# Two orders inside one step of a chunked state-space scan: the state copy ahead of the first tap, and a group's joins split around the next tile's carries

## The chip, the cores and the metric

One core of a Trainium2 chip runs the whole program. The metric is the device time of one execution in microseconds (us). The engines are TensorE (PE, its weight loads PEld), VectorE (DVE), ScalarE (ACT), GpSimd (POOL) and SyncE (SP), which only issues transfers here. TensorE's clock was granted at 0.99 of full speed over the profiled execution.

## The reference, cut to what matters

Two batch rows of 512 tokens by 512 features pass through a layer norm, a Mamba2 block and a small mixture-of-LoRA feed-forward. The Mamba2 block is nearly all of the time:

```
proj = hidden @ in_proj_w.T            # gate, (hs, B, C), dt
hBC  = silu(conv4(hBC) + conv_b)       # causal depthwise convolution, four taps
M    = (C B^T) * decay matrix          # within chunks of 128 tokens
y    = M X + C prev_states * exp(A_cs) + D * hs
xg   = y * silu(gate)
xr   = xg * rsqrt(mean(xg*xg over a group of 1024 channels) + EPS)
out  = xr * norm_weight @ out_proj_w.T
```

The state of a head after chunk c is the state after chunk c-1 times a decay, plus the input of chunk c.

## The kernel before

The 128 heads of a batch row are 64 tiles of two heads (128 channels by 512 tokens), and the rows are run one after the other. A tile passes through a software pipeline of steps. In step k the names stand for tiles k+4 to k-1: `tq` (its weights are rounded), `tp` (its `hs` projection into `bank_a`), `ta` (convolution, silu, gate projection into `bank_c`, decay matrix `m_t`), `tx` (transposed into `bank_c`, scaled to `x_dec` and `x_dt`), `tb` (states, outputs, gating) and `tc` (output projection into the four banks `acc`). Each engine has its own instruction order, written out by hand in its function `step`, and the engines meet at semaphores alone.

TensorE's order in a step is: `project_input(tb)` (L916, three chunk products, the first into `bank_c` and the other two into `bank_b`), `y_diag(tb)` (L927), the transposes of `tx` (L837), `project_state(tb)` (L936), `project_out(tc)` (L951 to L953), the gate projection of `ta` and the hs projection of `tp` (both L828). VectorE's order is: the carries of `tb` (L651, four small instructions that make states 1 and 2 out of state 0), then tap 1 of `ta`'s convolution (L610), the skip term (L690), tap 2, the decayed state term (L700), tap 3, the sum (L706), the gating (L713), a scan and a product for each of two heads (L668, L673) with the low half of y (L725) between them. `project_state` waits for the carries. They wait for ScalarE's copy of state 0 out of `bank_c` (L467, semaphore `state_first`) and for the other two products in `bank_b` (the second count of `state_pe`). The transposes overwrite `bank_c`, so that they too wait for the copy.

ScalarE begins a step with the first tap of `ta` (L447, semaphore `u0`, which VectorE's tap 1 waits for) and goes on with the state copy (L467) and the high half of the output weights (L471).

Eight tiles are a group of the last normalisation. After the group's last tile (`tc.g == 7`) its squares are summed (L961, L719, L358) and the four `acc` banks are scaled and added to `xacc` by four joins (L659, one for 128 tokens each, semaphore `group_done`). The next group's first output projection overwrites `acc[t]` and waits for join t alone. There are 16 groups; behind 14 of them another tile of the same batch row follows, and two end their row. Below, an offset such as +0.94 counts from the start of `project_input` of the same step.

Of the kernel before, what the change touches and what calls it, by code (L numbers as in the profile page):

```python
# [7 lines left out]
ACT = mybir.ActivationFunctionType  # L8
# [3 lines left out]
P = 128  # L12


def preln_mamba2_moe_kernel(nc, x_d, wmain_d, wbc_d, wdt_d, par_d, bcpar_d, head_d, wo_d,
# [10 lines left out]
    NB, NT = x_d.shape[0], x_d.shape[1]  # L26
# [3 lines left out]
    NTILE = wmain_d.shape[0]  # L30
# [13 lines left out]
    with ExitStack() as ctx:  # L44
# [43 lines left out]
        state = sb("state", [P, NS, P])  # L88
# [53 lines left out]
        bank_a, bank_b, bank_c, bank_d = psum("bank_a"), psum("bank_b"), psum("bank_c"), psum("bank_d")  # L142
# [47 lines left out]
        def done(eng, name, i, each=1, part=None):  # L190

            if i >= 0:
                eng.wait_ge(s[name], i * each + (part or each))
# [173 lines left out]
        def _(act):  # L367
            v = nc.scalar
# [3 lines left out]
            for b in range(NB):  # L372
# [84 lines left out]
                    return last  # L457

                def step(tq, tp, ta, tx, tb, tc):
                    if ta and ta.n >= 1:  # L460

                        done(act, "silu", ta.i - 1)
                        first_tap(ta)
                    if tb:

                        done(act, "state_pe", tb.i, 2, 1)
                        v.activation(state[:, 0, :], bank_c[:, 0:P], ACT.Copy).then_inc(s["state_first"], 1)  # L467

                        act.wait_ge(s[f"wo_in{tb.q}"], (tb.pair + 1) * 16)
                        done(act, "out_pe", tb.i - 2)  # L470
                        v.activation(wo_split[:, tb.q, 0], woraw[:, tb.q, :], ACT.Copy).then_inc(s["wo_hi"], 1)  # L471
                    if tx:

                        if tx.n == 0:
                            act.wait_ge(s["dt_tables"], b * 2 + 2)
                            act.wait_ge(s["dt_v"], b * 11 + 11)
                        done(act, "tr_pe", tx.i)
                        by_head(x_dec, decay, tx, NS).then_inc(s["x_dec_done"], 1)
                        by_head(x_dt, dt_tok, tx, NT).then_inc(s["x_dt_done"], 1)
                    if ta:  # L480

                        if ta.n < 2:

                            act.wait_ge(s["bc_g"], b * NG + (NG - 1 + ta.n))
                        else:
                            done(act, "y_skip", ta.i - 2)
                        done(act, "conv", ta.i, 3)
                        v.activation(hs[:, ta.q, :], u[:], ACT.Silu).then_inc(s["silu"], 1)
                    if tb:

                        done(act, "y_gated", tb.i)
                        v.activation(y_split[:, tb.q, 0], yg[:], ACT.Copy,  # L492
                                     scale=par[:, tb.n, NORMW:NORMW + 1]).then_inc(s["y_hi"], 1)

                        done(act, "sq_acc", tb.i - 1)
                        if tb.g == 0:
                            done(act, "ssq_pe", tb.group - 1)
                            v.activation(sqacc[:], yg[:], ACT.Square).then_inc(s["y_sq"], 1)
                        else:
                            v.activation(sq[:], yg[:], ACT.Square).then_inc(s["y_sq"], 1)  # L500
                    if ta:

                        done(act, "gate_pe", ta.i)
                        v.activation(sg[:, ta.q, :], bank_c[:], ACT.Silu).then_inc(s["sgate"], 1)  # L504
                    if tq and tq.n >= 2:

                        round_weights(tq)
# [18 lines left out]
        def _(dve):  # L526
            v = nc.vector
# [30 lines left out]
            for b in range(NB):  # L558
# [83 lines left out]
                def carry(tb, c):  # L642

                    if c == 1:
                        done(dve, "state_first", tb.i)
                        done(dve, "state_pe", tb.i, 2)
                    else:
                        done(dve, "state_done", tb.i, 2 * (NS - 1), 2 * (c - 1))
                    for i in range(2):
                        ch = slice(i * HD, (i + 1) * HD)  # L650
                        v.scalar_tensor_tensor(out=state[:, c, ch], in0=state[:, c - 1, ch],  # L651
                                               scalar=head_column(chunk_decay, tb, c, i),
                                               in1=bank_b[:, c * P + i * HD:c * P + (i + 1) * HD],
                                               op0=ALU.mult, op1=ALU.add).then_inc(s["state_done"], 1)

                def join_group(tiles):

                    for t in tiles:
                        v.scalar_tensor_tensor(out=xacc[:, b, t, :], in0=acc[t][:], scalar=rms[:, t:t + 1],  # L659
                                               in1=xacc[:, b, t, :], op0=ALU.mult, op1=ALU.add)\  # L660
                            .then_inc(s["group_done"], 1)
# [14 lines left out]
                def step(tq, tp, ta, tx, tb, tc):  # L676
                    conv = ta and ta.n >= 1
                    if ta and ta.n == 0:

                        dve.wait_ge(s["bc_g_done"], b * NG + NG)  # L680
                        dve.wait_ge(s["dt_done"], b * 3 + 3)
                    if tb:
                        carry(tb, 1)
                        carry(tb, 2)
                    if conv:
                        tap(ta, 1)
                    if tb:
                        done(dve, "ydiag_pe", tb.i)
                        done(dve, "y_gated", tb.i - 1)
                        v.scalar_tensor_tensor(out=y1[:], in0=hs[:, tb.q, :],  # L690
                                               scalar=par[:, tb.n, SKIP:SKIP + 1], in1=bank_d[:],
                                               op0=ALU.mult, op1=ALU.add).then_inc(s["y_skip"], 1)
                    if conv:
                        tap(ta, 2)
                    if tb:

                        done(dve, "yoff_pe", tb.i)
                        done(dve, "y_sum", tb.i - 1)
                        dve.wait_ge(s[f"sdo_in{tb.q}"], (tb.pair + 1) * 32)
                        v.tensor_tensor(y2[:], bank_b[:, P:T], sdo[:, tb.q, :], ALU.mult).then_inc(s["y_off"], 1)  # L700
                    if conv:
                        tap(ta, 3)
                    if tb:
                        done(dve, "y_off", tb.i)
                        done(dve, "y_skip", tb.i)
                        v.tensor_tensor(y1[:, P:T], y1[:, P:T], y2[:], ALU.add).then_inc(s["y_sum"], 1)  # L706

                        done(dve, "y_sum", tb.i)
                        done(dve, "sgate", tb.i)
                        done(dve, "y_hi", tb.i - 1)  # L710
                        done(dve, "y_sq", tb.i - 1)
                        done(dve, "y_lo", tb.i - 1)
                        v.tensor_tensor(yg[:], y1[:], sg[:, tb.q, :], ALU.mult).then_inc(s["y_gated"], 1)  # L713
                    if tc and not tb:

                        layernorm(b + 1, (NB - 1) - b)
                    if tc and tc.g == NG - 1:
                        done(dve, "ssq_pe", tc.group)
                        v.tensor_scalar(ms[:], bank_d[:, 0:NT], 1.0 / (NG * P), EPS, ALU.mult, ALU.add)\  # L719
                            .then_inc(s["ms_done"], 1)  # L720
                    if ta:
                        fall_off(ta, 0)
                    if tb:
                        done(dve, "y_hi", tb.i)
                        v.scalar_tensor_tensor(out=y_split[:, tb.q, 1], in0=yg[:],  # L725
                                               scalar=par[:, tb.n, NORMW:NORMW + 1],
                                               in1=y_split[:, tb.q, 0].bitcast(F32),
                                               op0=ALU.mult, op1=ALU.subtract).then_inc(s["y_lo"], 1)
                    if ta:
                        mix(ta, 0)  # L730
                        fall_off(ta, 1)
                        mix(ta, 1)
                    if tc and tc.g == NG - 1:
                        done(dve, "rms_done", tc.group)
                        done(dve, "out_pe", tc.i)
                        done(dve, "group_done", tc.group - 1, NT)
                        join_group(range(NT))
                steps(b, step)
                row_end(dve, b)

# [374 lines left out]
```

## Time and profile before

| | |
|---|---|
| median of 3 runs | 1713.2 us (1710.96 to 1713.94) |
| the profiled execution, its own time | 1708.61 us |
| its span from first to last instruction | 1706.7 us |
| TensorE matmuls busy | 1641.2 us, 96% of the span |
| VectorE busy | 1416.8 us, 83% |
| ScalarE busy | 1099.9 us, 64% |
| GpSimd busy | 684.3 us, 40% |

The profiled execution is some 4.6 us below the median of the runs. Busy shares are averages over two rows with a start, 64 like tiles and an end each, and say little about a single place. What a reader can time is one step, from one tile's `project_input` to the next one's.

### The profile page before, as it was taken

What the parts mean: (1) busy time and instruction counts of PE and PEld (TensorE: products, weight loads), DVE (VectorE), ACT (ScalarE), POOL (GpSimd) and SP (SyncE); (2) the same over time, 40 slices, a digit from 0 to 9 for tenths busy, and PEclk for the clock granted to TensorE, in tenths of its full rate; (3) what the DMA queues carried; (4) which work ended last, traced back from release to release, by engine and by line L of the source; (5) the groups of instructions that cost most, each with busy time, mean ns of one, the idle gap of its engine ahead of it and who ended that gap; (6) DMA issues with size and microseconds to landing.
All of it is one profiled execution on the core that took longest, in us unless ns stands there. A gap on an engine that the chain in (4) does not pass through costs nothing.

```text
span 1706.7 us, 29053 instructions
## 1 busy us (share of the span) xinstructions
PE 1641.2 (96%) x9720; PEld 1372.7 (80%) x9720; DVE 1416.8 (83%) x2400; ACT 1099.9 (64%) x2959; POOL 684.3 (40%) x424
## 2 busy tenths in 40 slices
PE   6989999999999999999788999999999999999977
PEld 5778888888888888887677888888888888888865
DVE  5888888888898889888678888888888888888885
ACT  4666666666667666766465666667666766666640
POOL 2324444344444444443323344434443444344330
PEclk9999999999999999999899999999999999999999
DMA  3344444444545444542124545444444444444311
GB/s 125 112 134 134 142 133 128 132 142 128 131 132 142 125 133 134 142 125 80 62 74 144 131 137 138 128 129 139 136 131 126 142 135 127 130 142 134 96 55 50
DMA packets 101507, 210.91 MB, mean 124 GB/s; under 512 B 13552, under 2 KB 30576, under 8 KB 101232
## 3 DMA queue, kind: packets, MB, share of 16 engines
q1 hardware_dynamic: 101360, 209.06, 42.0%
q8 instruction: 79, 1.29, 0.3%
q14 instruction: 68, 0.56, 0.1%
HBM read 205.87 MB, written 3.15 MB: 122 GB/s over the span
## 4 chain that ended last, share of the span: by engine, by line
PE 84%; DVE 11%; ACT 2%; issue 2%; DMA 0%; POOL 0%; POOLq 0%; DVEq 0%; ACTq 0%
PE bank_a L828 19%; PE bank_c L828 18%; PE acc L951 6%; PE acc L953 6%; PE acc L952 6%; PE bank_d L927 6%; PE bank_b L936 6%; PE bank_c L837 4%; PE acc L828 3%; PE bank_b L916 3%; DVE xacc L659 2%; DVE fall L668 2%; PE bank_c L916 1%; PE bank_b L828 1%; DVE state L651 1%
## 5 line engine op out<-in xcount | busy, mean ns | idle before, releaser
L331 POOL TENSOR_TENSOR wlo<-wraw,whi 128x1024 fp32r<-128x1024 f32 x128 | 304.3, 2377 | 803.0 <-PE bank_a L828 785.4
L668 DVE TENSOR_TENSOR_SCAN fall<-fade_row,ident 128x512 f32<-128x512 f32 x256 | 311.8, 1218 | 0.1
L610 DVE SCALAR_TENSOR_TENSOR u<-bank_a,par,u 128x511 f32<-128x511 f32 (+2 forms) x384 | 285.7, 744 | 0.3
L651 DVE SCALAR_TENSOR_TENSOR state<-state,chunk_decay,bank_b 128x64 f32<-128x64 f32 x512 | 121.0, 278 | 194.5 <-ACT state L467 189.8
L455 ACT ACTIVATE x_dec<-bank_c,decay 128x64 f32<-128x64 f32 x768 | 171.1, 322 | 95.8 <-PE bank_c L837 95.8
L455 ACT ACTIVATE x_dt<-bank_c,dt_tok 128x64 f32<-128x64 f32 x1024 | 227.6, 377 | 0.0
L828 PE MATMUL bank_a<-xhi,whi 128*128 128x512 f32 x544 | 213.3, 392 | 4.3 <-DVE y L624 4.3
L828 PE MATMUL bank_c<-xhi,whi 128*128 128x512 f32 x512 | 202.7, 396 | 11.3 <-ACT x_dt L455 11.3
L951 PE MATMUL acc<-wo_split,y_split 128*128 128x512 f32 x512 | 211.1, 412 | 1.7 <-DVE y_split L725 1.7
L828 PE MATMUL bank_a<-xhi,wlo 128*128 128x512 f32 x544 | 211.8, 389 | 0.0
L828 PE MATMUL bank_a<-xlo,whi 128*128 128x512 f32 x544 | 211.7, 389 | 0.0
L447 ACT ACTIVATE u<-bank_a,par 128x512 f32<-128x512 f32 x128 | 99.9, 780 | 158.0 <-PE bank_a L828 158.0
L828 PE MATMUL bank_c<-xlo,whi 128*128 128x512 f32 x512 | 200.7, 392 | 0.0
L828 PE MATMUL bank_c<-xhi,wlo 128*128 128x512 f32 x512 | 200.7, 392 | 0.0
L953 PE MATMUL acc<-wo_split,y_split 128*128 128x512 f32 x512 | 200.6, 392 | 0.0
L952 PE MATMUL acc<-wo_split,y_split 128*128 128x512 f32 x512 | 200.0, 391 | 0.0
L673 DVE TENSOR_TENSOR m_t<-fall,g_res 128x512 f32<-128x512 f32 x256 | 186.2, 728 | 4.5
L352 POOL TENSOR_TENSOR wo_split<-woraw,wo_split 128x512 fp32r<-128x512 f32 x128 | 165.7, 1294 | 9.9 <-ACT wo_split L471 9.9
L504 ACT ACTIVATE sg<-bank_c 128x512 f32<-128x512 f32 x128 | 76.6, 598 | 131.6 <-PE bank_c L828 131.5
L345 POOL TENSOR_TENSOR sqacc<-sqacc,sq 128x512 f32<-128x512 f32 x112 | 145.0, 1295 | 32.4 <-ACT sq L500 32.4
L927 PE MATMUL bank_d<-m_t,x_dt 128*64 128x128 f32 x2048 | 140.1, 279 | 0.0
L492 ACT ACTIVATE y_split<-yg,par 128x512 fp32r<-128x512 f32 x128 | 92.7, 724 | 71.9 <-DVE yg L713 71.9
(238 smaller groups left out, 3213.1 us busy)
## 6 DMA issues: line engine op xcount, KB each, us to landing
wraw<-in_wmain_dram SPq DMA_DIRECT2D x128, 512.0 KB, 4.0
fade_row<-fade_scratch SPq DMA_DIRECT2D x256, 256.0 KB, 4.3
woraw<-in_wo_dram SPq DMA_DIRECT2D x128, 256.0 KB, 3.0
sdo<-exp_acs_scratch SPq DMA_DIRECT2D x256, 96.0 KB, 4.1
wraw<-in_wbc_dram SPq DMA_DIRECT2D x16, 512.0 KB, 3.5
xacc<-in_x_dram SPq DMA_DIRECT2D x2, 1024.0 KB, 6.4
out_dram<-xacc SPq DMA_DIRECT2D x8, 256.0 KB, 2.0
c_res<-in_wbase_dram SPq DMA_DIRECT2D x1, 1024.0 KB, 5.5
```

What stands on the lines that cost most here:

```text
L331: v.tensor_tensor(wlo[:, tp.q].rearrange("p a k c -> p (a k c)"), wraw[:, tp.q, :], whi[:, tp.q].rearrange("p a k c -> p (a k c)").bitcast ...
L345: v.tensor_tensor(sqacc[:], sqacc[:], sq[:], ALU.add).then_inc(s["sq_acc"], 1)
L352: v.tensor_tensor(wo_split[:, tb.q, 1], woraw[:, tb.q, :], wo_split[:, tb.q, 0].bitcast(F32), ALU.subtract).then_inc(s["wo_lo"], 1)
L455: last = v.activation(out[:, c, ch], bank_c[:, c * P + i * HD:c * P + (i + 1) * HD], ACT.Copy, scale=head_column(table, tile, c, i))
L610: v.scalar_tensor_tensor(out=u[:, lag:T], in0=bank_a[:, 0:T - lag], scalar=hp[:, TAP3 - lag:TAP3 - lag + 1], in1=u[:, lag:T], op0=ALU.mult ...
L668: v.tensor_tensor_scan(fall[:, i], fade_row[:, ta.q, i], ident4[:], 0.0, ALU.mult, ALU.add)\
L673: v.tensor_tensor(m_t[:, ta.q, i], chunks(fall[:, i]), g_res[:, ta.g], ALU.mult)\
L828: last = v.matmul(out, a(k), c(k), start=start and k == 0 and j == 0, stop=stop and k == KC - 1 and j == 2)
L927: last = v.matmul(bank_d[i * HD:(i + 1) * HD, c * P:(c + 1) * P], x_dt[:, c, i * HD:(i + 1) * HD], m_t[:, tb.q, i, c, :], start=True, stop ...
L951: v.matmul(acc[t][:], yhi[:, tok], wohi, start=tc.g == 0, stop=False)
L952: v.matmul(acc[t][:], yhi[:, tok], wolo, start=False, stop=False)
L953: last = v.matmul(acc[t][:], ylo[:, tok], wohi, start=False, stop=tc.g == NG - 1)
```

## The change

On ScalarE the state copy goes to the head of the step, ahead of the first tap. On VectorE two of a group's four joins (tokens 0 to 255) stay at the end of the group's last step, and the other two go into the next step, behind that tile's carries and ahead of its tap 1. The last group of a batch row keeps all four together.

```
                 def step(tq, tp, ta, tx, tb, tc):
+                    if tb:
+                        done(act, "state_pe", tb.i, 2, 1)
+                        v.activation(state[:, 0, :], bank_c[:, 0:P], ACT.Copy).then_inc(s["state_first"], 1)
                     if ta and ta.n >= 1:
                         done(act, "silu", ta.i - 1)
                         first_tap(ta)
                     if tb:
-                        done(act, "state_pe", tb.i, 2, 1)
-                        v.activation(state[:, 0, :], bank_c[:, 0:P], ACT.Copy).then_inc(s["state_first"], 1)
                         act.wait_ge(s[f"wo_in{tb.q}"], (tb.pair + 1) * 16)
...
                     if tb:
                         carry(tb, 1)
                         carry(tb, 2)
+                    if tc and tc.g == 0 and tc.n:
+                        join_group(range(NT // 2, NT))
                     if conv:
                         tap(ta, 1)
...
                         done(dve, "group_done", tc.group - 1, NT)
-                        join_group(range(NT))
+                        join_group(range(NT if tc.n == NTILE - 1 else NT // 2))
```

VectorE at a group's end, before the change. `xacc` is the join's target, `state` the carries' and `u` the taps'.

```order
L668 SCALAR_TENSOR_TENSOR fall<-fade_row,ident 128x512
L673 TENSOR_TENSOR m_t<-fall,g_res 128x512
L659 SCALAR_TENSOR_TENSOR xacc<-acc,rms,xacc 128x512 x4
L651 SCALAR_TENSOR_TENSOR state<-state,chunk_decay,bank_b 128x64 x4
L610 SCALAR_TENSOR_TENSOR u<-bank_a,par,u 128x511
L690 SCALAR_TENSOR_TENSOR y<-hs,par,bank_d 128x512
```

The same place of the changed kernel, whose line numbers are one to four higher:

```order
L669 SCALAR_TENSOR_TENSOR fall<-fade_row,ident 128x512
L674 TENSOR_TENSOR m_t<-fall,g_res 128x512
L660 SCALAR_TENSOR_TENSOR xacc<-acc,rms,xacc 128x512 x2
L652 SCALAR_TENSOR_TENSOR state<-state,chunk_decay,bank_b 128x64 x4
L660 SCALAR_TENSOR_TENSOR xacc<-acc,rms,xacc 128x512 x2
L611 SCALAR_TENSOR_TENSOR u<-bank_a,par,u 128x511
L694 SCALAR_TENSOR_TENSOR y<-hs,par,bank_d 128x512
```

Two joins moved from ahead of the four carries to behind them; nothing else on VectorE changes its place, and VectorE has the same number of instructions.

ScalarE around the start of a step, before the change (`sg` and `whi` end a step, `x_dec` is `tx`'s):

```order
L504 ACTIVATE sg<-bank_c 128x512
L441 ACTIVATE whi<-wraw 128x1024
L447 ACTIVATE u<-bank_a,par 128x512
L467 ACTIVATE state<-bank_c 128x128
L471 ACTIVATE wo_split<-woraw 128x512
L455 ACTIVATE x_dec<-bank_c,decay 128x64 x6
```

The same place of the changed kernel:

```order
L505 ACTIVATE sg<-bank_c 128x512
L441 ACTIVATE whi<-wraw 128x1024
L463 ACTIVATE state<-bank_c 128x128
L447 ACTIVATE u<-bank_a,par 128x512
L472 ACTIVATE wo_split<-woraw 128x512
L455 ACTIVATE x_dec<-bank_c,decay 128x64 x6
```

The copy and the first tap have changed places, in every step that has both. TensorE's, GpSimd's and SyncE's orders are as before.

## Rows read from the trace of the kernel before

**Rows 1.** The page: span, one engine's busy time, the ended-last chain by engine.

```profile
span 1706.7 us, 29053 instructions
PE 1641.2 (96%) x9720; PEld 1372.7 (80%) x9720; DVE 1416.8 (83%) x2400; ACT 1099.9 (64%) x2959; POOL 684.3 (40%) x424
PE 84%; DVE 11%; ACT 2%; issue 2%; DMA 0%; POOL 0%; POOLq 0%; DVEq 0%; ACTq 0%
```

**Rows 2.** Waits: waiter <- releaser: us in total, times, longest us.

```profile
DVE state L651 <- ACT state L467: 189.8, 110, 3.2
...
PEld bank_b L936 <- DVE state L651: 10.6, 20, 2.0
```

**Rows 3.** Timeline, PE, from tile 9: start us, us, engine, line, [idle before <-releaser].

```profile
205.65 0.38 PE L916 MATMUL bank_c<-x_dec,b_res 128*128 128x128 f32 x2
205.86 0.61 PE L916 MATMUL bank_b<-x_dec,b_res 128*128 128x128 f32 x4
...
208.22 0.94 PE L936 MATMUL bank_b<-c_res,state 128*128 128x128 f32 x6
...
217.21 0.38 PE L916 MATMUL bank_c<-x_dec,b_res 128*128 128x128 f32 x2
...
217.97 1.09 PE L927 MATMUL bank_d<-m_t,x_dt 128*64 128x128 f32 x16
...
219.49 0.93 PE L936 MATMUL bank_b<-c_res,state 128*128 128x128 f32 x6
...
228.44 0.38 PE L916 MATMUL bank_c<-x_dec,b_res 128*128 128x128 f32 x2
```

**Rows 4.** Timeline, VectorE, the same stretch.

```profile
204.56 2.72 DVE L659 SCALAR_TENSOR_TENSOR xacc<-acc,rms,xacc 128x512 f32<-128x512 f32 x4
207.20 0.97 DVE L651 SCALAR_TENSOR_TENSOR state<-state,chunk_decay,bank_b 128x64 f32<-128x64 f32 x4
208.09 0.74 DVE L610 SCALAR_TENSOR_TENSOR u<-bank_a,par,u 128x511 f32<-128x511 f32 x1
...
216.01 0.69 DVE L673 TENSOR_TENSOR m_t<-fall,g_res 128x512 f32<-128x512 f32 x1
218.45 0.98 DVE L651 SCALAR_TENSOR_TENSOR state<-state,chunk_decay,bank_b 128x64 f32<-128x64 f32 x4 [1.75 <-ACT state L467]
```

**Rows 5.** Timeline, ScalarE, the start of tile 9's step.

```profile
205.90 0.78 ACT L447 ACTIVATE u<-bank_a,par 128x512 f32<-128x512 f32 x1 [1.24 <-PE bank_a L828]
206.58 0.27 ACT L467 ACTIVATE state<-bank_c 128x128 f32<-128x128 f32 x1
206.74 0.63 ACT L471 ACTIVATE wo_split<-woraw 128x512 fp32r<-128x512 f32 x1
```

**Rows 6.** Groups of instructions, the joins: xcount, busy us, mean ns, idle before.

```profile
L659 DVE SCALAR_TENSOR_TENSOR xacc<-acc,rms,xacc 128x512 f32<-128x512 f32 x64 | 43.5, 743 | 2.8 <-POOL rms L358 2.8
```

**Rows 7.** Timeline, ScalarE, the first tap in one later step.

```profile
969.13 0.78 ACT L447 ACTIVATE u<-bank_a,par 128x512 f32<-128x512 f32 x1 [1.51 <-PE bank_a L828]
```

**Rows 8.** Timeline, one ordinary step (tile 18): PE, GpSimd, VectorE.

```profile
308.35 0.38 PE L916 MATMUL bank_c<-x_dec,b_res 128*128 128x128 f32 x2
...
312.15 1.30 POOL L352 TENSOR_TENSOR wo_split<-woraw,wo_split 128x512 fp32r<-128x512 f32 x1
...
313.57 0.55 DVE L706 TENSOR_TENSOR y<-y 128x384 f32<-128x384 f32 x1
```

**Rows 9.** Timeline, tiles 61 and 62 of the first batch row.

```profile
799.25 0.98 DVE L651 SCALAR_TENSOR_TENSOR state<-state,chunk_decay,bank_b 128x64 f32<-128x64 f32 x4 [0.64 <-ACT state L467]
...
808.79 1.38 POOL L352 TENSOR_TENSOR wo_split<-woraw,wo_split 128x512 fp32r<-128x512 f32 x1 [1.37 <-ACT wo_split L471]
...
809.14 1.58 DVE L673 TENSOR_TENSOR m_t<-fall,g_res 128x512 f32<-128x512 f32 x1
...
811.67 0.94 PE L936 MATMUL bank_b<-c_res,state 128*128 128x128 f32 x6 [1.73 <-DVE state L651]
```

More of the change, by code:

```diff
@@ L459, in step @@
                 def step(tq, tp, ta, tx, tb, tc):
+                    if tb:
+                        done(act, "state_pe", tb.i, 2, 1)
+                        v.activation(state[:, 0, :], bank_c[:, 0:P], ACT.Copy).then_inc(s["state_first"], 1)
                     if ta and ta.n >= 1:
@@ L464, in step @@
                     if tb:
-                        done(act, "state_pe", tb.i, 2, 1)
-                        v.activation(state[:, 0, :], bank_c[:, 0:P], ACT.Copy).then_inc(s["state_first"], 1)
                         act.wait_ge(s[f"wo_in{tb.q}"], (tb.pair + 1) * 16)
@@ L684, in step @@
                         carry(tb, 2)
+                    if tc and tc.g == 0 and tc.n:
+                        join_group(range(NT // 2, NT))
                     if conv:
@@ L736, in step @@
                         done(dve, "group_done", tc.group - 1, NT)
-                        join_group(range(NT))
+                        join_group(range(NT if tc.n == NTILE - 1 else NT // 2))
                 steps(b, step)
```

## The prediction

> **What bounds the kernel now.** I read the page first. TensorE is busy 96% of the span and holds 84% of the chain that ended last; VectorE holds 11% of it [rows 1]. So most of the time cannot be had by moving work on ScalarE or VectorE, and the question is where those 11% lie.
>
> The waits come next. The largest that touches this change is VectorE's carries waiting for ScalarE's state copy: 189.8 us over 110 steps [rows 2]. That looks like the prize, and it is not. It is idle time of an engine which, in those steps, nobody waits for: TensorE's own wait for the carries is 10.6 us in all, over 20 places [rows 2]. Those 10.6 us are the ceiling for anything that brings carries forward.
>
> The timeline shows where they are. An ordinary step lasts 228.44 - 217.21 = 11.23 us, with `project_state` at +2.28 (219.49 - 217.21) [rows 3]. The step behind a group's end lasts 217.21 - 205.65 = 11.56 us, with `project_state` at +2.57 [rows 3]. It starts 0.29 us late and the step is 0.33 us longer. The reason stands on VectorE: the four joins begin at 204.56 and hold the carries back to 207.20, and `project_state` starts right behind them at 208.22 [rows 3, 4]. I saw the same pair of offsets in all 14 steps of this kind; the joins are 64, so 16 groups, two of which end a row [rows 6].
>
> One step later nothing is left of it: VectorE is through with `m_t` at 216.70, TensorE starts `y_diag` at 217.97, and the next carries sit idle 1.75 us for the state copy [rows 3, 4]. So a group's end costs one short stall and VectorE then has room.
>
> **The joins, 14 times.** Joins follow each other at 0.66 us (207.20 - 204.56 = 2.64 for four) [rows 4]. With two of them VectorE is free at 205.88, which is +0.23. The carries then wait for their inputs, which are no longer behind joins. The products in `bank_b` end at 206.47, +0.82 [rows 3]. The copy of state 0 is at 206.58 to 206.85 now, behind the first tap that starts at 205.90 [rows 5]. At the head of the step it can start when the `bank_c` product ends, 206.03 [rows 3], so it is over by about 206.35, and `bank_b` is the later of the two. The carries start between 206.50 and 206.57. Their four instructions take 0.89 us to the next start and 0.97 to their end [rows 4], so they end by 207.54. `project_state` needs that at 205.65 + 2.28 = 207.93. The stall of 0.29 us is gone with 0.39 to spare. Even with the copy left where it is, the carries would start at 206.88 and end at 207.85, still in time; so the split alone removes this stall, and the copy's new place is a second cover.
>
> Gain: 14 times between 0.29 (the late start) and 0.33 (the longer step), 4.1 to 4.6 us. I take 4.5, since the step length also holds what TensorE loses on restarting.
>
> **What is later instead.** The two moved joins come behind the carries: 206.54 + 0.89 + 1.32 = 208.75 for tap 1, where it was 208.09 [rows 4]. Everything behind it on VectorE is 0.66 us later: the taps, y, its gating, the scans and `m_t`. First, the output projection waits for joins 2 and 3 by bank. They end by 208.83; its matmuls into the third bank come after `project_state` (0.69 us of start distance) and two banks of three matmuls, later than 210. Covered by over 1 us. Second, `y_diag` of the next tile waits for the last `m_t`. It ended at 216.70, so 217.36 now; TensorE wants it at 217.97 - 0.30 = 217.67. Covered by 0.3 us: this is the thinnest cover of the change, and every 0.1 us beyond it costs 14 x 0.1 = 1.4 us. Third, the next carries find VectorE free at 217.36, before their inputs. ScalarE's silu and high half of y follow VectorE by the same 0.66 us and are wanted only in the next step. The `fade_row` transfers that SyncE issues once a scan is done start 0.66 us later, and feed a scan a whole step further on, so nothing waits.
>
> **The copy first, in every step.** The first tap gives way: it starts about 0.16 us behind the copy (the distance from copy to L471 in [rows 5]), at +0.6 instead of +0.25, and ends near +1.4. VectorE's tap 1 comes at +0.85 to +0.92 plus 0.89, so at +1.75 or later: covered by 0.3 us. L471 moves from +1.09 to about +1.3; ScalarE's next work is `tx`'s, behind transposes that end past +2.4. In ordinary steps VectorE's carries go from +1.24 [rows 3, 4] to about +0.88. That is 0.36 us in each of 110 steps and worth nothing, as `project_state` was at +2.28 already, when its transposes let it.
>
> At one spot VectorE's start does set the end: tile 61 of each row, behind which TensorE has no projections left to hide it. The carries there wait for the copy too (799.25, idle 0.64) [rows 9], and VectorE then runs nearly without gaps to `m_t` at 809.14, the carries of tile 62 and `project_state`, which TensorE waits 1.73 us for [rows 9]. So up to 0.36 us comes off each row. But that `m_t` took 1.58 us and not 0.69 [rows 4, 9]: it started while GpSimd ran L352 from 808.79 to 810.17, and ended 0.55 us behind it. GpSimd's start hangs on TensorE and not on VectorE. If `m_t` starts 0.34 us sooner but GpSimd still holds it to the same end, nothing or about 0.1 us is gained, as GpSimd is no longer delayed itself (1.38 against 1.30 in [rows 8, 9]). I take 0.1 per row, 0.2 in all.
>
> The Trainium skill ("SBUF — State Buffer", Who interferes with whom) has this as a lock: a VectorE instruction with two SBUF inputs and a GpSimd instruction that reads SBUF exclude each other, and the first to start keeps the port. The row agrees: 1.58 against 0.69. By the rule the sum stays 5.2 us if GpSimd is first at that spot, and becomes 7.4 us if VectorE is first in both rows.
>
> The lock has a say in ordinary steps as well: the sum L706 starts at 313.57, which is +5.22 after 308.35, just behind L352's end at 313.45 [rows 8]. VectorE 0.36 us sooner would start it at +4.86, inside L352. It would be held to +5.10, so VectorE keeps about 0.1 us of its 0.36. No one waits for either.
>
> **Late first taps.** Now and then ScalarE sees TensorE's signal late: idle 1.51 us before the first tap instead of 1.24 [rows 5, 7]. I found two such steps in the trace, and each pushed copy, carries and `project_state` by 0.27 us. In the new order the carries have 0.39 us of cover, so up to 0.5 us comes back; I take 0.5.
>
> **Sum.** 4.5 + 0.2 + 0.5 = 5.2 us off the profiled execution's span of 1706.7 (its own time 1708.61 is 1.9 above that and moves alike). The median of the runs shown is 1713.2, 4.6 above the profiled time; the same 5.2 us off it gives 1708.0 us, 0.3%. A change of 0.2%, 3.4 us, is about what a measurement of this kernel can tell from none.
>
> **Rivals.**
>
> *VectorE wins the port at the row's end.* If `m_t` of tile 63, at 809.14 - 0.34 = 808.80, gets its turn ahead of GpSimd's 808.79, it takes 0.69 us, and the carries of tile 62 start near 809.5 and not at 810.65, 1.1 us sooner. For it: the two starts lie within 0.02 us. Against it: in the second row the gap is a little wider, I believe. Up to 1.1 us in each row: 1708.0 - 2.2 = 1705.8 for both. Chance 0.14.
>
> *The stall moves instead of going.* Once TensorE is not held by the carries, it is held elsewhere in the same 14 steps, say at `y_diag` by a little, so that only part of the 0.33 us is kept. For it: covers of 0.3 us are near the size of the stall itself. Against it: each of them was worked out from rows and stays positive. With half of the gain: 1713.2 - 2.9 = 1710.3, no change that can be told. Chance 0.15.
>
> *Slower: the last `m_t` comes late.* The place is `y_diag` of the tile two behind a group's end, the price 14 times whatever `m_t` is late. VectorE has 0.3 us; it must be 0.6 us later than I work out for the gain to be used up, and 0.9 us (TensorE held 0.6 us in 14 steps, 8.4 us, less 4.5 and 0.7) for 3.2 us of loss. A collision of one of VectorE's two-SBUF instructions with GpSimd costs 0.9 us, as at 809.14 [rows 9], and would do it. Against it: in these 14 steps GpSimd has no squares to add, and is done before VectorE's first such instruction. 1713.2 + 3.2 = 1716.4. Chance 0.04.
>
> *The change does nothing.* If the joins are not what holds the carries, but their inputs, the step stays 11.56 us. Against it: ordinary steps have the same inputs and start `project_state` at +2.28. 1712.5. Chance 0.03.
>
> My forecast has the rest, 0.64.
>
> **How the numbers follow.** The likeliest is 1708.0. Its own range is what the bounds give: 4.1 to 4.6, 0 to 0.7, 0 to 0.5, so 4.1 to 5.8 us off, with some 1.5 us of scatter of a median either way (the three runs lie 3 us apart). The range reaches down to the rival that wins the port, 1705.8 less scatter, and up to half a gain with it: 1704.3 to 1711.0. Beyond it lie the slower rival and the nothing. For the chances: the forecast shows as faster by over 0.2% in about 85 of 100 measurements, the port case nearly always, half a gain in a third: 0.54 + 0.14 + 0.05 = 0.73. Slower 0.04. The rest, 0.23, is no change.
>
> **What would show it.** In the changed trace: `project_state` at +2.28 behind a group's end, and these steps 11.23 us long; carries at +0.85 to +0.92 everywhere; VectorE's total wait of the carries for the copy turned into a somewhat smaller one for TensorE's `bank_b`, 0.36 us less a step; the last `m_t` behind a group's end about 0.3 us ahead of `y_diag`; TensorE's waits for carries down from 10.6 us to about 4, all at the two row ends; L706 in ordinary steps at 0.75 us instead of 0.55. The prediction is wrong if steps behind a group's end stay above 11.4 us, if the step after them grows past 11.3, or if ordinary steps are no longer 11.23.

## The result and the profile after

The change made the kernel faster by 0.8%: 1698.56 us median (1694.76 to 1702.7, 5 runs) against 1712.11 us (1710.96 to 1713.94, 5 runs), a ratio of 0.9917 with a 95% interval of 0.9895 to 0.9938. The prediction had 1708.0 us and a range down to 1704.3. The sign was right; the size was less than half of what came, and the time lies outside the range. One of the six runs of the kernel with one extra instruction, below, took 2737.8 us at a mean granted clock of 0.556, where every other run here had 0.985 or more; it is left out of that kernel's median.

The page of the changed kernel, profiled in a run of 1699.95 us, answers to [rows 1]:

```profile
span 1698.0 us, 29053 instructions
PE 1633.5 (96%) x9720; PEld 1371.6 (81%) x9720; DVE 1425.0 (84%) x2400; ACT 1090.8 (64%) x2959; POOL 687.0 (40%) x424
PE 91%; DVE 6%; ACT 2%; issue 1%; DMA 0%; POOL 0%; POOLq 0%; DVEq 0%; ACTq 0%
```

VectorE's share of the chain that ended last fell from 11% to 6% and TensorE's rose from 84% to 91%. The waits answer to [rows 2]:

```profile
ACT state L463 <- PE bank_c L920: 175.6, 126, 2.3
DVE state L652 <- PE bank_b L920: 166.6, 124, 3.2
...
PEld bank_b L940 <- DVE state L652: 4.4, 4, 1.9
```

The carries now wait for TensorE's own products and no longer for ScalarE, and of TensorE's 20 listed waits for the carries 4 are left. That is the forecast so far. TensorE's timeline, answering to [rows 3], first shows the forecast and then more than it:

```profile
209.94 0.38 PE L920 MATMUL bank_c<-x_dec,b_res 128*128 128x128 f32 x2
...
212.22 0.83 PE L940 MATMUL bank_b<-c_res,state 128*128 128x128 f32 x6
...
221.12 0.38 PE L920 MATMUL bank_c<-x_dec,b_res 128*128 128x128 f32 x2
...
223.40 0.83 PE L940 MATMUL bank_b<-c_res,state 128*128 128x128 f32 x6
...
232.29 0.38 PE L920 MATMUL bank_c<-x_dec,b_res 128*128 128x128 f32 x2
```

The step behind a group's end is 221.12 - 209.94 = 11.18 us instead of 11.56, with `project_state` at +2.28. But the ordinary step behind it is 232.29 - 221.12 = 11.17 us, and it was 11.23. In the whole trace the 90 ordinary steps fell from a mean of 11.245 us to 11.175 us, and the 14 steps with a group's squares from 12.19 to 12.10.

The place of those 0.07 us is in the same rows, though not in their start column. `project_state` starts at +2.28 in both kernels and took 0.93 us before [rows 3]; it takes 0.83 us now. The weight loads say why. Of the kernel before, tile 11, whose `project_input` began at 228.44 [rows 3]:

```profile
230.22 0.42 PEld L837 LDWEIGHTS bank_c<-ident,hs 128*128 128x128 f32 x4 [0.17 <-issue]
230.71 0.74 PEld L936 LDWEIGHTS bank_b<-c_res,state 128*128 128x128 f32 x6
```

And of the changed kernel, tile 11, whose `project_input` began at 232.29:

```profile
234.07 0.42 PEld L841 LDWEIGHTS bank_c<-ident,hs 128*128 128x128 f32 x4 [0.17 <-issue]
234.46 0.75 PEld L940 LDWEIGHTS bank_b<-c_res,state 128*128 128x128 f32 x6
```

The first weight load of `project_state` began at +2.27 before and begins at +2.17 now. Before, the carries ended at +2.22 (218.45 + 0.98 after 217.21 [rows 3, 4]), just ahead of it. So the carries held TensorE in every ordinary step, by 0.1 us; the experiments below test this reading. The wait stands in no row of the waits: a pause that short is not listed there. Nor does it show in the start of the matmul row: the first matmul behind the wait kept its start and took 0.375 us instead of 0.275. The Trainium skill ("Perfetto Trace Analysis", Identifying the Most-Contended Engine) warns that matmul busy time is a poor measure of how close TensorE is to its peak because matmuls are pipelined, and names the weight loads' share of the time as one of two to use. The trace agrees: TensorE was at 96% in both pages while 0.8% was gained, and the share of the weight loads went from 80% to 81%.

VectorE at a group's end, answering to [rows 4]:

```profile
208.86 1.41 DVE L660 SCALAR_TENSOR_TENSOR xacc<-acc,rms,xacc 128x512 f32<-128x512 f32 x2
210.88 0.98 DVE L652 SCALAR_TENSOR_TENSOR state<-state,chunk_decay,bank_b 128x64 f32<-128x64 f32 x4 [0.61 <-PE bank_b L920]
211.78 1.40 DVE L660 SCALAR_TENSOR_TENSOR xacc<-acc,rms,xacc 128x512 f32<-128x512 f32 x2
213.10 0.74 DVE L611 SCALAR_TENSOR_TENSOR u<-bank_a,par,u 128x511 f32<-128x511 f32 x1
...
221.02 0.69 DVE L674 TENSOR_TENSOR m_t<-fall,g_res 128x512 f32<-128x512 f32 x1
222.05 0.98 DVE L652 SCALAR_TENSOR_TENSOR state<-state,chunk_decay,bank_b 128x64 f32<-128x64 f32 x4 [0.34 <-PE bank_b L920]
```

The carries start at +0.94 in this step and in all others but three (+3.14 for tile 62 of each row, and one step at +1.29). The last `m_t` ends at 221.71 and the next carries have 0.34 us of idle time left.

From the first tile's `project_input` to the last tile's, the two batch rows took 713.1 and 712.1 us before and 706.6 and 705.3 us after: 13.3 us less, close to the difference of the medians (13.55 us). The profiled spans differ by 8.7 us only, because this execution reached tile 0 at 107.0 us and the one before at 102.1 us. Three stretches ahead of tile 0, in the kernel before:

```profile
30.00:54.00 24.00, 19.91 (x93) 15.86 (x92) 15.60 (x20) 12.80 (x19) 4.84 (x3) 0.93 0.21 67
54.00:60.00 6.00, 5.99 (x28) 4.97 (x29) 5.09 (x8) 4.63 (x8) 2.41 (x1) 1.00 0.00 0
90.00:107.00 17.00, 11.94 (x72) 9.64 (x70) 15.85 (x21) 11.37 (x37) 6.75 (x3) 1.00 0.53 139
```

And in the changed one:

```profile
30.00:54.00 24.00, 20.46 (x106) 16.51 (x104) 14.61 (x18) 13.20 (x19) 6.62 (x3) 1.00 0.19 63
54.00:60.00 6.00, 4.04 (x12) 3.27 (x13) 5.24 (x9) 4.03 (x6) 1.17 (x1) 0.72 0.04 16
90.00:107.00 17.00, 13.65 (x62) 11.10 (x60) 14.04 (x15) 8.37 (x22) 3.13 (x1) 0.90 0.41 127
```

(The columns are the stretch, its length, the busy time and instructions of PE, PEld, DVE, ACT and POOL, the granted clock, and the transfers' share and rate.) Each execution was granted the lower of the two levels, 1.2 GHz, for a part of one early stretch, the kernel before at 0.93 and the changed one at 0.72; by length times missing clock that is 1.7 us in both, an estimate. Only the changed one was below 1.00 again from 90 to 107 us, by the same estimate another 1.7 us. What made up the other 3 us stays open. It is not the change: a second profile of the same changed kernel reached tile 0 at 102.0 us and had a span of 1692.7 us.

### The profile page after: what moved, and what is told of

The parts are those of the page before. It is cut to its first block, busy times and chain, and to the rows that moved or that the text cites. A ratio compares the mean times of both kernels' runs of the same rounds, so it can differ in the third digit from the quotient of the medians.

```text
span 1698.0 us, 29053 instructions
## 1 busy us (share of the span) xinstructions
PE 1633.5 (96%) x9720; PEld 1371.6 (81%) x9720; DVE 1425.0 (84%) x2400; ACT 1090.8 (64%) x2959; POOL 687.0 (40%) x424
## 3 DMA queue, kind: packets, MB, share of 16 engines
q8 instruction: 79, 1.29, 0.3%
## 4 chain that ended last, share of the span: by engine, by line
PE 91%; DVE 6%; ACT 2%; issue 1%; DMA 0%; POOL 0%; POOLq 0%; DVEq 0%; ACTq 0%
PE bank_a L832 22%; PE bank_c L832 21%; PE bank_d L931 7%; PE acc L955 7%; PE acc L957 7%; PE acc L956 6%; PE bank_b L940 5%; PE bank_c L841 4%; PE bank_b L920 3%; PE acc L832 3%; PE bank_c L920 2%; PE bank_b L832 1%; PE acc L841 1%; PE bank_d L965 1%; DVE stats L538 1%
## 5 line engine op out<-in xcount | busy, mean ns | idle before, releaser
L331 POOL TENSOR_TENSOR wlo<-wraw,whi 128x1024 fp32r<-128x1024 f32 x128 | 307.6, 2403 | 790.0 <-PE bank_a L832 772.4
L352 POOL TENSOR_TENSOR wo_split<-woraw,wo_split 128x512 fp32r<-128x512 f32 x128 | 165.6, 1294 | 11.1 <-ACT wo_split L472 11.1
L463 ACT ACTIVATE state<-bank_c 128x128 f32<-128x128 f32 x128 | 35.4, 277 | 175.6 <-PE bank_c L920 175.6
L441 ACT ACTIVATE whi<-wraw 128x1024 fp32r<-128x1024 f32 x128 | 134.8, 1053 | 0.0
```

The costliest lines, as they stand in the source:

```text
L331: v.tensor_tensor(wlo[:, tp.q].rearrange("p a k c -> p (a k c)"), wraw[:, tp.q, :], whi[:, tp.q].rearrange("p a k c -> p (a k c)").bitcast ...
L352: v.tensor_tensor(wo_split[:, tb.q, 1], woraw[:, tb.q, :], wo_split[:, tb.q, 0].bitcast(F32), ALU.subtract).then_inc(s["wo_lo"], 1)
```

## The experiments

Two theories were to be told apart. By the first, the gain in ordinary steps is the weight load of `project_state` no longer held by the carries. By the second, it has another source in the new ScalarE order or in VectorE's, and the carries' end has nothing to do with it. All kernels were timed against the kernel before on the same chip. "Ordinary" and "behind" are the mean steps of the profiled execution, in ordinary steps and behind a group's end; "load" is the median start of `project_state`'s first weight load in ordinary steps.

| kernel | median us | ratio, 95% interval | ordinary | behind | load |
|---|---|---|---|---|---|
| before | 1711.7 to 1712.5 | | 11.245 | 11.56 | +2.27 |
| changed | 1698.56 | 0.9917, 0.9895 to 0.9938 | 11.175 | 11.18 | +2.17 |
| state copy first only | 1707.1 | 0.997, 0.9954 to 0.9986 | 11.171 | 11.56 | +2.17 |
| joins split only | 1707.72 | 0.9976, 0.996 to 0.9991 | 11.243 | 11.25 | +2.27 |
| changed, one extra | 1698.16 | 0.9926, 0.9902 to 0.995 | 11.171 | 11.17 | +2.17 |
| changed, two extra | 1721.22 | 1.0059, 1.0041 to 1.0078 | 11.341 | 11.32 | +2.35 |
| three joins moved | 1730.18 | 1.0089, 1.0066 to 1.0111 | 11.52 | 11.17 | +2.17 |
| three moved, GpSimd held | 1696.31 | 0.991, 0.9896 to 0.9924 | 11.175 | 11.18 | +2.17 |
| changed, again | 1698.9 | 0.9929, 0.9916 to 0.9943 | 11.170 | 11.16 | +2.17 |
| changed, GpSimd held at row ends | 1695.26 | 0.9895, 0.9879 to 0.991 | 11.170 | 11.16 | +2.17 |
| the same, again | 1693.89 | 0.9899, 0.9884 to 0.9913 | 11.171 | 11.16 | +2.17 |

### One part at a time

The state copy alone leaves VectorE's order as before:

```
                 def step(tq, tp, ta, tx, tb, tc):
+                    if tb:
+                        done(act, "state_pe", tb.i, 2, 1)
+                        v.activation(state[:, 0, :], bank_c[:, 0:P], ACT.Copy).then_inc(s["state_first"], 1)
                     if ta and ta.n >= 1:
...
-                        join_group(range(NT // 2, NT))
...
-                        join_group(range(NT if tc.n == NTILE - 1 else NT // 2))
+                        join_group(range(NT))
```

(the first part against the kernel before, the second against the changed one).

> The state copy goes first on ScalarE, the four joins stay together at the group's end. Theory A: in every ordinary step TensorE's weight load for project_state was held about 0.1 us by the carries, which the matmul rows hid (it began at +2.27; in the changed kernel at +2.17). So ordinary steps are 11.17 us as in the changed kernel and not 11.24, steps behind a group's end stay at 11.5 to 11.56 with the carries behind four joins at +1.5, and the whole takes about 8 us less than before: near 1704 us. Rival C (the forecast's reading): only the 14 steps behind a group's end had anything to give, and the shorter ordinary steps come from somewhere else, such as less crowding by the joins: ordinary steps 11.24, within 1 us of before.

Measured: ordinary steps at 11.171 us, steps behind a group's end at 11.56 us as before, 5.2 us off the median. The first ordinary step in its timeline, and the weight load in it:

```profile
211.47 0.97 DVE L652 SCALAR_TENSOR_TENSOR state<-state,chunk_decay,bank_b 128x64 f32<-128x64 f32 x4
222.41 0.98 DVE L652 SCALAR_TENSOR_TENSOR state<-state,chunk_decay,bank_b 128x64 f32<-128x64 f32 x4 [1.43 <-PE bank_b L917]
...
223.64 0.75 PEld L937 LDWEIGHTS bank_b<-c_res,state 128*128 128x128 f32 x6
```

The first row is the step behind the group's end, with carries right behind four joins and no idle time; the second is the step after it, whose `project_input` began at 221.47: carries at +0.94, load at +2.17. The reading of the forecast, that ordinary steps had nothing to give, fell here. The median moved less than the 8 us expected. In the profile the two batch rows together (709.1 and 709.2 us) are 7.0 us shorter than before, although the first step of the second row took 1.6 us longer, at a granted clock of 0.79 from 933 to 940 us where the kernel before had 1.00. Ahead of tile 0 this execution lost 4.8 us (106.9 us against 102.1), about as much as two profiles of the changed kernel differ there.

The split alone leaves ScalarE's order as before:

```
                     if tb:
                         carry(tb, 1)
                         carry(tb, 2)
+                    if tc and tc.g == 0 and tc.n:
+                        join_group(range(NT // 2, NT))
...
-                        join_group(range(NT))
+                        join_group(range(NT if tc.n == NTILE - 1 else NT // 2))
```

> Two joins go behind the next tile's carries, ScalarE's order is as before. Theory A: ordinary steps stay 11.24 us with the weight load at +2.27; the 14 steps behind a group's end lose their 0.3 us of stall, but VectorE's last m_t there ends about 0.1 us too late for y_diag, so 3 to 4 us less than before in all: near 1708.5 us. Rival C: ordinary steps fall to 11.17 here, and the whole by more than 8 us.

Measured: ordinary steps at 11.243 us with the load at +2.27, steps behind a group's end at 11.25 us, 4.5 us off the median (about 1 us more than expected). The loss at `y_diag` that I expected did not come: its start stayed at +0.76 throughout. So the split repairs the 14 steps and nothing else, and the copy alone repairs the others. The medians of the two parts add up to 9.7 us and not 13.55. One part of the difference, 1 us, shows in the steps: a step behind a group's end gains its last 0.07 us only with both. The rest, some 3 us, was not resolved; single executions of one kernel differ by more.

### The size of the cover

In two kernels one or two instructions of the carries' form, whose results are not used, stand between the wait and the first carry of every tile. They shift the carries' end and touch nothing of ScalarE's.

```
                         done(dve, "state_done", tb.i, 2 * (NS - 1), 2 * (c - 1))
+                    for e in range(2 if c == 1 else 0):      # 1 in the other kernel
+                        v.scalar_tensor_tensor(out=extra[:, e, :], in0=state[:, c - 1, 0:HD],
+                                               scalar=head_column(chunk_decay, tb, c, 0),
+                                               in1=bank_b[:, c * P:c * P + HD],
+                                               op0=ALU.mult, op1=ALU.add)
```

> The changed kernel, with one more VectorE instruction of the carries' kind (64 columns, 0.2 us, its result unused) between the wait for the inputs and the first carry of every tile. Theory A: the carries end at +2.12 and not +1.92, still ahead of the weight load at +2.17, so ordinary steps stay 11.17 us; at most a few us in the steps behind a group's end, where y_diag has 0.17 us of cover left: 1698 to 1702 us. Rival B (the gain in ordinary steps is not about the carries' end but about ScalarE's or TensorE's traffic with the banks): no change either, 11.17.

> The same with two such instructions, 0.4 us. Theory A: the carries end at +2.31, the weight load of project_state starts at about +2.37, and ordinary steps are 0.15 to 0.2 us longer than the changed kernel's, 11.32 to 11.37, longer even than before the change: some 20 us in all, near 1719 us. Rival B: ordinary steps stay at 11.17, and the time is that of the run with one instruction.

Measured: one costs nothing (11.171 us, 1698.16 us), two cost 0.17 us a step (11.341 us, 1721.22 us, 2 us more than expected), and made the kernel slower than before the change. With one, tile 10 (`project_input` at 220.79):

```profile
221.72 0.28 DVE L652 SCALAR_TENSOR_TENSOR extra<-state,chunk_decay,bank_b 128x64 f32<-128x64 f32 x1 [0.16 <-PE bank_b L926]
221.92 0.97 DVE L658 SCALAR_TENSOR_TENSOR state<-state,chunk_decay,bank_b 128x64 f32<-128x64 f32 x4
...
222.96 0.75 PEld L946 LDWEIGHTS bank_b<-c_res,state 128*128 128x128 f32 x6
```

With two, tile 10 (`project_input` at 217.34):

```profile
218.27 0.47 DVE L652 SCALAR_TENSOR_TENSOR extra<-state,chunk_decay,bank_b 128x64 f32<-128x64 f32 x2
218.66 0.98 DVE L658 SCALAR_TENSOR_TENSOR state<-state,chunk_decay,bank_b 128x64 f32<-128x64 f32 x4
...
219.69 0.74 PEld L946 LDWEIGHTS bank_b<-c_res,state 128*128 128x128 f32 x6 [0.15 <-DVE state L658]
```

With one the carries end at 222.89, +2.10, and the load begins at +2.17 as if they were not there. With two they end at 219.64, +2.30, and the load follows them at 219.69, +2.35. Four carries' ends are known now: +1.91, +2.10, +2.22 and +2.30 give loads at +2.17, +2.17, +2.27 and +2.35. The load begins 0.05 us behind the carries, or at +2.17 if that is later. This settles the mechanism, and the other theory falls: ScalarE's order is the same in these kernels, and the step moved with the carries' end alone. It also measures what is left: the changed kernel has 0.2 us of cover here, and by these four points sooner carries would bring nothing.

### What is late next

One more join was moved behind the carries:

```
-                        join_group(range(NT // 2, NT))
+                        join_group(range(1, NT))
...
-                        join_group(range(NT if tc.n == NTILE - 1 else NT // 2))
+                        join_group(range(NT if tc.n == NTILE - 1 else 1))
```

> The changed kernel with one join left at the group's end and three behind the next tile's carries. This measures the cover that the split left at y_diag. In the changed kernel the last m_t behind a group's end is over at 221.71 and y_diag starts at 221.88, 0.17 us of cover. One more join makes VectorE 0.66 us later there, so by the theory that this is the next thing late, y_diag of the second tile behind a group's end is held by 0.45 to 0.5 us, 14 times: 6 to 7 us more than the changed kernel, near 1705 us, with the step behind the group's end still 11.17 us or that much longer. If instead VectorE's backlog is made up elsewhere (the rival), the time is the changed kernel's, 1698 us.

Measured: 1730.18 us, some 32 us more than the changed kernel and far beyond the 6 to 7 expected. `y_diag` was not held at all (it began at +0.76 in these steps too). The second step behind a group's end took 13.14 to 13.4 us instead of 11.17 in 12 of 14 cases, and 14.7 us in the other two; these 14 alone lift the mean of the ordinary steps to 11.52 us. In both of the two longest the clock fell once TensorE had paused: it was busy for 3.27 of the 5 us from 221 to 226 us, and the next 10 us were granted 0.83, a part of them at 1.2 GHz; from 1240 to 1250 us it was 0.83 too. The other steps with the same pause have no such stretch. VectorE and GpSimd in the first of the 14:

```profile
220.57 1.22 DVE L669 TENSOR_TENSOR_SCAN fall<-fade_row,ident 128x512 f32<-128x512 f32 x1
221.83 2.67 DVE L674 TENSOR_TENSOR m_t<-fall,g_res 128x512 f32<-128x512 f32 x1
224.42 0.97 DVE L652 SCALAR_TENSOR_TENSOR state<-state,chunk_decay,bank_b 128x64 f32<-128x64 f32 x4
...
221.51 2.44 POOL L331 TENSOR_TENSOR wlo<-wraw,whi 128x1024 fp32r<-128x1024 f32 x1 [7.55 <-PE bank_a L832]
```

The last `m_t` took 2.67 us instead of 0.69. GpSimd's L331 had started 0.32 us ahead of it and ended at 223.95; `m_t` ended 0.55 us behind that, and the carries, which follow on VectorE, started at +3.16. In the changed kernel `m_t` starts at 221.02 and GpSimd 0.34 us after it:

```profile
221.36 2.57 POOL L331 TENSOR_TENSOR wlo<-wraw,whi 128x1024 fp32r<-128x1024 f32 x1 [7.56 <-PE bank_a L832]
```

There `m_t` takes 0.69 us, and GpSimd takes 2.57 us instead of 2.38, its mean in the kernel before. Whoever starts first wins. The Trainium skill ("SBUF — State Buffer", Who interferes with whom) calls it an exclusive lock on a port pair, for a VectorE instruction with two SBUF inputs against a GpSimd instruction that reads SBUF, and these rows agree.

To tell it from a VectorE that is merely too full, GpSimd was made to wait for that `m_t`, with three joins still moved:

```
                         if tp and tp.n >= 2:
+                            if tc and tc.n > NG and tc.g == 1:
+                                done(pool, "mdone", tb.i + 1, 2)
                             done(pool, "hs_pe", tp.i - 1)
                             split_weights(tp)
```

> The kernel with three joins moved, with GpSimd's split of the weights held, in the second step behind a group's end only, until VectorE's last m_t of the step before is done. In the kernel with three joins moved that m_t took 2.67 us and not 0.69, and the step 13.15 us. By the theory that it was kept out by GpSimd's instruction, which had started 0.32 us ahead of it, the m_t takes 0.69 us here, VectorE's next carries start near +1.3 instead of +3.2, and the step is 11.2 to 11.3 us: some 27 us less than with three joins moved, near 1701 us. If VectorE was simply too full after the third moved join (the rival), the step stays above 11.6 us and the time above 1706 us.

Measured: 1696.31 us, 34 us less for one wait more, and 5 us less than expected. The two kernels ran on different chips; their ratios to the kernel before are 0.991 and 1.0089. The second step behind a group's end is 11.2 us on average. In the profile (the tile's `project_input` at 219.23):

```profile
219.79 0.69 DVE L676 TENSOR_TENSOR m_t<-fall,g_res 128x512 f32<-128x512 f32 x1
220.40 0.97 DVE L654 SCALAR_TENSOR_TENSOR state<-state,chunk_decay,bank_b 128x64 f32<-128x64 f32 x4
...
220.56 2.38 POOL L331 TENSOR_TENSOR wlo<-wraw,whi 128x1024 fp32r<-128x1024 f32 x1 [8.63 <-DVE m_t L676]
```

It comes out below the changed kernel's median too, by less than the runs of either scatter. So the loss of the third moved join was `m_t` waiting for GpSimd, and VectorE had the time for the join itself.

### The row's end

The same kind of wait was put where GpSimd stops VectorE in the changed kernel, at tile 62 of each row:

```
                     if tp and tp.n >= 2:
                         done(pool, "hs_pe", tp.i - 1)
                         split_weights(tp)
+                    if tb and tb.n == NTILE - 2:
+                        done(pool, "mdone", tb.i + 1, 2)
                     if tc:
```

> The changed kernel, with GpSimd waiting for both m_t of tile 63 before it starts its two instructions of the step of tile 62, in each batch row. By the theory that the two instructions keep VectorE's m_t out (1.77 and 1.70 us instead of 0.69), VectorE reaches the carries of tile 62 some 2.1 us sooner, and project_state there starts when its transposes let it, near +2.4 and not +4.16: 1.7 us off each row end, 3.5 us in all, near 1695 us. If the long m_t are not GpSimd's doing, or the held-back instructions then stop VectorE further on (the rival), the row end stays as it is or gains less than 1 us.

Measured: 1695.26 us. Of the changed kernel first, the row's end (`project_input` of tile 62 at 805.94), answering to [rows 9]:

```profile
804.51 1.77 DVE L674 TENSOR_TENSOR m_t<-fall,g_res 128x512 f32<-128x512 f32 x1
...
807.45 1.70 DVE L674 TENSOR_TENSOR m_t<-fall,g_res 128x512 f32<-128x512 f32 x1
809.08 0.97 DVE L652 SCALAR_TENSOR_TENSOR state<-state,chunk_decay,bank_b 128x64 f32<-128x64 f32 x4
...
807.34 1.27 POOL L352 TENSOR_TENSOR wo_split<-woraw,wo_split 128x512 fp32r<-128x512 f32 x1 [1.60 <-ACT wo_split L472]
...
810.10 0.94 PE L940 MATMUL bank_b<-c_res,state 128*128 128x128 f32 x6 [1.61 <-DVE state L652]
```

Then with GpSimd held (second profile of that kernel):

```profile
802.40 0.68 DVE L676 TENSOR_TENSOR m_t<-fall,g_res 128x512 f32<-128x512 f32 x1
...
804.25 0.69 DVE L676 TENSOR_TENSOR m_t<-fall,g_res 128x512 f32<-128x512 f32 x1
804.86 0.97 DVE L654 SCALAR_TENSOR_TENSOR state<-state,chunk_decay,bank_b 128x64 f32<-128x64 f32 x4
...
803.78 0.49 PE L922 MATMUL bank_c<-x_dec,b_res 128*128 128x128 f32 x2 [0.69 <-ACT sg L507]
...
806.17 0.83 PE L942 MATMUL bank_b<-c_res,state 128*128 128x128 f32 x6
```

Both `m_t` are back at 0.69 us and `project_state` starts at 806.17, +2.39 instead of +4.16. The step of tile 62 is 5.82 us instead of 7.69, in both rows. A partner run on the same chip gave the difference directly:

> The changed kernel once more, as a partner on the same chip for the next run: 1698.6 us, ordinary steps 11.17 us.

> The kernel in which GpSimd waits for both m_t of tile 63 at each row's end, once more, beside the changed kernel on the same chip: 3.5 us less than it, as each row end is 1.9 us shorter.

Measured: 1698.9 us (1694.64 to 1700.25) for the changed kernel and 1693.89 us (1690.7 to 1695.98) with GpSimd held, 5 us less; the steps of tile 62 account for 3.7 of it (2 x 1.87). The ratios to the kernel before are 0.9929 (0.9916 to 0.9943) and 0.9899 (0.9884 to 0.9913). This version beats both kernels.

## Why the prediction was wrong, step by step

**The joins, 14 times: right in mechanism.** `project_state` went from +2.57 to +2.28, and the step from 11.56 to 11.18. That is 0.37 us and not the 0.33 forecast: 5.2 us instead of 4.5. The split alone gave 0.30 (11.25 us); the other 0.07 came with the copy, by the mechanism of the next paragraph.

**The copy first, in every step: this is the step that failed.** The prediction called the carries' sooner start "worth nothing, as `project_state` was at +2.28 already, when its transposes let it". It was not when the transposes let it. The weight load of those matmuls was held to +2.27 by carries that ended at +2.22, and free it begins at +2.17. I had taken the ceiling of 10.6 us over 20 places from the waits, which leave out a pause of 0.1 us, and compared only the start of a matmul row, not its duration or the weight load's row. The term that was put at nothing measured: 90 ordinary steps by 0.07 us and 14 steps with squares by 0.09 us, 7.6 us, which includes the late first taps (two steps, 0.5 us together, as forecast). That ordinary steps would no longer be 11.23 us was among its own signs of being wrong. The split alone and the copy alone show the two terms apart, and the one or two extra instructions show where the carries begin to hold the load.

**What is later instead: one cover was put at the wrong place.** The last `m_t` of a step belongs to `ta`, two tiles ahead, and not to the next step's `y_diag`, so no cover of 0.3 us was needed there: `y_diag` kept its +0.76 with three joins moved, too. What stands behind it is VectorE's next carries, with 0.34 us, and beside it GpSimd's L331, with 0.34 us as well and 2 us of price. The slower rival named a collision with GpSimd as what would do it and dismissed it for these steps; it did not happen in the changed kernel, and one more join brings it about. Its price there was 2.0 us and not 0.9, as L331 is longer than L352. No term of the sum rested on this.

**Carries at +0.85 to +0.92: nearly.** They start at +0.94, 0.12 us behind the end that the row of the `bank_b` products gives. The copy starts at +0.42, 0.04 us later than worked out.

**The row's end: right in mechanism.** GpSimd was first at 807.34 against 807.45, and `m_t` was held to the same end. Carries of tile 62 went from +3.25 to +3.14, as forecast; with the steps around it the row ends gave 0.5 us together and not 0.2. The rival in which VectorE wins did not come true. Its price of 1.1 us a row was for one `m_t`, and no run frees that one alone: with GpSimd's two instructions held back, two `m_t` are free and a row's end gives 1.9 us.

**L706 held inside L352: right, but by less.** L710, the same sum, starts at +4.93 inside L352 and takes 0.59 us at the median instead of 0.55, and not the 0.75 forecast; only in the 14 second steps behind a group's end does it take 0.76 to 0.82. It ends 0.41 us behind L352, less than its 0.55 us alone, so that a short overlap costs little. Nobody waits for it.

**The sum** was 5.2 us and the trace from first to last tile gives 13.3: 5.2 behind groups' ends, 7.6 in the other steps, 0.5 at the starts and ends of the rows. The largest of the three is the one that the prediction put at nothing.

## What to carry to other kernels

Where TensorE seems to run without a gap, compare the same step's weight loads and the duration of the first matmul behind a wait, in a kernel where that wait is late and in one where it is not: a pause of 0.1 us is in no list of waits, and 100 steps make it the largest term. Idle time of a second engine may cost nothing in itself, and the work behind it may still end just after the moment at which the first engine wants it. And before work is moved on VectorE, look at which GpSimd instruction its two-SBUF-input instructions will then meet: the cost is not the shift but the rest of the other's instruction, and a wait on GpSimd's side can take it away where GpSimd has time.

## What the runs showed of the hardware

An `m_t` that starts 0.32 us after a GpSimd instruction of 2.4 us took 2.67 us; one that starts 0.34 us before it took 0.69. In the traces of the kernel before, the changed one and the one with three joins moved, each of the 38 `m_t` that took over 0.8 us ended 0.55 us behind a GpSimd instruction, so almost all of its 0.69 us came after the wait.

Of the 0.10 us that the weight load came sooner, 0.07 reached the step's end. The first output projection matmul still starts 0.10 us sooner; those that follow, up to the middle of the gate projection, lie a few thousandths of a us further apart than before. What takes those 0.03 us stays open; no run separated it.

The runs of one kernel scatter by 1 to 11 us. The two profiles of the changed kernel differ by 5.0 us ahead of tile 0 (102.0 and 107.0 us) and by less than 1 us in the two batch rows together. Elsewhere one fall to 1.2 GHz is worth about 1.6 us where it comes: the step of tile 62 in the second row of the kernel with the joins split only took 9.40 us and not 7.82, and the 6 us from 1626 us were granted 0.72. Why the clock falls in one execution and not in another at the same place was not tried.
